# Last cross-attention: softmax sums kept in 128 rows by 64 columns, one reciprocal, spread by products

## The chip, the cores and the metric

The kernel runs on all 8 cores of one Trainium2 chip. Each core computes 256 of the 2048 output tokens (2 batch entries of 1024 tokens) from its own copies of the inputs, and the cores exchange nothing. The metric is the device time of the slowest core, in microseconds (us).

## The reference

Two blocks run one after the other on tokens of width 256, with 16 heads of 16. The first is a cross-attention to 64 context tokens over all 1024 tokens. The second has self-attention, a cross-attention to the same 64 context tokens, and a feed-forward layer. The change is in the second cross-attention:

```python
Q = (q_in @ qw + qb).reshape(Bq, Lq, H, DH)          # H = 16, DH = 16
K = (k_in @ kw + kb).reshape(Bq, Lk, H, DH)          # Lk = 64 context tokens
V = (v_in @ vw + vb).reshape(Bq, Lk, H, DH)
scores = jnp.einsum('bqhd,bkhd->bhqk', Q, K) / np.sqrt(DH)
attn = jax.nn.softmax(scores, axis=-1)
out = jnp.einsum('bhqk,bkhd->bqhd', attn, V).reshape(Bq, Lq, D)
x = x + (out @ ow + ob)
# then: xn = ada_ln(x, ...); x = x + gelu(xn @ ffn_w1 + b1) @ ffn_w2 + b2
```

## The kernel before

Each engine has its own program in one block, and the order on every engine is written out by hand; semaphores join them. Work that is not split between the cores (first cross-attention, keys and values) covers all 1024 tokens; the rest covers the core's own 256 tokens, in two halves of 128 (`for i in range(OB)`).

The second cross-attention works on 8 pairs of heads p (`NP = 8`). Keys of a pair (2 heads by 64 context tokens) fill the 128 partitions, and the own 256 tokens lie along the free axis. Its steps:

- The maxima of the scores are found on VectorE (L1205), turned by TensorE (L873) and copied by ScalarE (L1418).
- `weights_own(p)` (L866, three products) writes the transposed scores of pair p; the product of L901 subtracts the maxima. Two pairs share a PSUM bank, so that there are four steps u = 0 to 3. Pairs 0, 2, 4 and 6 have their L866 products done ahead.
- ScalarE takes each bank through one exponential of 512 columns (L1421), four in all, into `probs`, and adds to `cexp_done`.
- `sum_own(d)` (L881) waits for two of these exponentials and multiplies four pairs by `ones_pair`, of 32 columns: each sum comes out 16 times, once in the row of every head dimension (128 rows by 256 tokens). `attend_own(d)` (L889) multiplies the same `probs` by the values `vbd`. Both write 32 rows a pair, in four strips of the array.
- TensorE's order is: u = 0, 1, 2, `sum_own(0)`, u = 3, `attend_own(0)`, `sum_own(1)`, `attend_own(1)`, four filler products, projection.
- VectorE runs three rounds of reciprocal (L1211) and product (L1214): for d = 0 over 256 tokens, for d = 1 over tokens 0 to 127 and then 128 to 255.
- `project_own` (L825) projects each half of the tokens, and VectorE adds it to `x_tok` (`own_sum`, L1219), takes the statistics (L1223, L1227, L1229), has GpSimd take the root (L334) and centres the half (`own_centre`, L1233). TensorE turns it (L820), and the feed-forward layer follows (L929, L939).

`keep_clock(n, k)` (L573) issues n products of 512 columns into bank k whose result nobody reads.

A product of fp32 operands stands in the trace as two weight loads and two matmuls, one of float32r operands as one of each: the four products of one `sum_own` are eight rows, the three of `weights_own` three.

The GpSimd program, in order, has after the values of the cross-attention (L420) the bias of L348 (`own_biased`), then the issues of the two 1 MB feed-forward weight loads (L430 into the buffer of `xT`, L432 into that of `xh`), the second behind the landing of the second group's maxima in `qm` (`sa_max_in[1]`).

Of the kernel before, what the change touches and what calls it, by code (L numbers as in the profile page):

```python
# [44 lines left out]
MOVED, MET = (0, 1, 0), (0, 0, 1)  # L45
MAX_ROW = len(MOVED) * PAIR


# [19 lines left out]
def build(nc, t, out):  # L68
    with ExitStack() as ctx:
# [80 lines left out]

        spreading = xh[:, QB:TB, :]
        q_masked = probs[:, 0:NP // 2].rearrange("p a n -> p (a n)").rearrange("p (l e s n) -> p l e s n", l=2, e=2, s=DB)
        sa_probs = probs[:].rearrange("p a n -> p (a n)").rearrange("p (r j n) -> p r j n", r=4, j=HG)
# [3 lines left out]
        def bank(c, k):  # L157
# [6 lines left out]

        FILL_HALF, FILL_STEMS, FILL_PADS, FILL_ROWS, FILL_BLANK, FILL_SUMS, FILL_SPREADS, FILL_ONES = range(1, 9)
        blank_made, fills_made, ones_in = sem("blank_made"), sem("fills_made"), sem("ones_in")
        ctx_step, ctx_hat_ready, ctxT_full, ctxT_ready = (
# [31 lines left out]
            sem("cs_full"), sem("cmax_done"), sem("cmaxT_full"), sem("cmaxT_ready"), sem("cst_full"), sem("cexp_done"))  # L199
        csum_full, cpv_full, crec_done, cout_ready, co_full = (  # L200
            sem("csum_full"), sem("cpv_full"), sem("crec_done"), sem("cout_ready"), sem("co_full"))
        ln2_step, ln2_root, xh2_ready, xT2_full, xT2_ready = (
# [52 lines left out]
        SO_BANKS = (J_BANKS[JOB["out", 1] % len(J_BANKS)], T_BANKS[3])  # L255
        OWN_PV_BANKS, OWN_SUM_BANKS = (2, 0), (3, 1)

# [71 lines left out]
        def _(pool):  # L329
# [94 lines left out]
            pool.wait_ge(xh_ready[0], 2)  # L424
            add_rows("L1_xcond_sa_ob", 0, OB, own_biased)

            pool.wait_ge(v_full[0], 2)
# [21 lines left out]
        def _(pe):  # L449
# [421 lines left out]
            for i in range(OB):  # L871
                pe.wait_ge(cmax_done, (i + 1) * DB)
                nc.tensor.transpose(ps[0:H, i, 0:P], negmax[:, 0, i, :], ident).then_inc(cmaxT_full, 1)  # L873
                for p in FIRST_WEIGHTS[i]:
                    weights_own(p)
            def sum_own(d):

                pe.wait_ge(cexp_done, PB // 2 * (d + 1))
                for k in range(PB):
                    q = d * PB + k  # L880
                    last = nc.tensor.matmul(ps[32 * k:32 * k + 32, OWN_SUM_BANKS[d], 0:OWN], ones_pair,  # L881
                                            probs[:, q // 2, q % 2 * OWN:(q % 2 + 1) * OWN], start=True, stop=True)
                last.then_inc(csum_full, 1)

            def attend_own(d):

                for k in range(PB):
                    q = d * PB + k
                    last = nc.tensor.matmul(ps[32 * k:32 * k + 32, OWN_PV_BANKS[d], 0:OWN], vbd[:, 1, q, :],  # L889
                                            probs[:, q // 2, q % 2 * OWN:(q % 2 + 1) * OWN], start=True, stop=True)  # L890
                last.then_inc(cpv_full, 1)


            pe.wait_ge(vbd_ready, 2)
            for u in range(NP // 2):
                for p in (2 * u, 2 * u + 1):
                    if p not in FIRST_WEIGHTS[p // PB]:
                        weights_own(p)
                    if p == 0:
                        pe.wait_ge(cmaxT_ready, OB)  # L900
                    last = nc.tensor.matmul(ps[:, 4 + u, p % 2 * OWN:(p % 2 + 1) * OWN], pick[:, p, :], maxT[:, 0, 0:OWN], start=False, stop=True)  # L901
                last.then_inc(cst_full, 1)
                if u == 2:
                    sum_own(0)
            attend_own(0)
            sum_own(1)
            attend_own(1)
            keep_clock(4, 7)
            for i in range(OB):
                pe.wait_ge(cout_ready, i + 2)  # L910
                project_own(w_ca[:, 3], aT, i, 4 + i, co_full)
# [33 lines left out]
        def _(dve):  # L945
# [256 lines left out]
            for i in range(OB):  # L1202
                for d in range(DB):
# [3 lines left out]
                                            AX.X, ALU.max, negate=True).then_inc(cmax_done, 1)  # L1207
            for n, (d, first, last) in enumerate(((0, 0, OB), (1, 0, 1), (1, 1, 2))):
                own = slice(first * P, last * P)
                dve.wait_ge(csum_full, d + 1)  # L1210
                nc.vector.reciprocal(attn[:, d, own], ps[:, OWN_SUM_BANKS[d], own]).then_inc(crec_done, 1)  # L1211
                dve.wait_ge(crec_done, n + 1)
                dve.wait_ge(cpv_full, d + 1)
                nc.vector.tensor_tensor(aT[:, d, own], ps[:, OWN_PV_BANKS[d], own], attn[:, d, own],  # L1214
                                        ALU.mult).then_inc(cout_ready, 1)
            dve.wait_ge(own_biased, 2)
# [43 lines left out]
        def _(act):  # L1260
# [140 lines left out]
            for i in range(OB):  # L1401
                act.wait_ge(aT_full, i + 2)
                nc.scalar.activation(aT[:, 1, i * P:(i + 1) * P], ps[:, T_BANKS[i], 0:P], ACT.Copy).then_inc(aT_ready, 1)
            for i in range(OB):
                act.wait_ge(x2T_full, i + 1)
# [13 lines left out]
            for u in range(NP // 2):  # L1419
                act.wait_ge(cst_full, u + 1)  # L1420
                nc.scalar.activation(probs[:, u, :], ps[:, 4 + u, :], ACT.Exp, scale=SCALE).then_inc(cexp_done, 1)  # L1421

            act.wait_ge(cexp_done, NP // 2)
# [71 lines left out]
```

## Time and profile before

| | |
|---|---|
| Median of 3 runs | 190.78 us (190.12 to 191.88) |
| Profiled execution, its own time | 189.95 us |
| Span of its slowest core (core 4) | 188.2 us |
| Spans of the 8 cores | 185.5 to 188.2 us |
| Mean granted TensorE clock of the cores | 0.973 to 1.000 of full speed |
| TensorE matmul busy | 174.3 us, 93% of the span, 1184 records |
| TensorE weight loads | 117.4 us, 62% |
| VectorE | 110.7 us, 59% |
| ScalarE | 86.0 us, 46% |
| GpSimd | 41.4 us, 22% |

The span runs from the first to the last instruction of a core; the time of an execution holds some launch time beside it. All times in the rows below are microseconds from the start of the span of core 4. The granted clock is a share of 2.4 GHz. A busy TensorE is partly busy with fillers, so its 93% is no measure of useful work. The duration of a matmul runs to the modelled end of its result, so neighbouring matmuls overlap in the trace; how fast they follow each other is read from their starts.

### The profile page before, as it was taken

To read this page: it belongs to the slowest core of one execution; us is meant where nothing else is said; L and a number is where in the kernel's file an instruction comes from. 1 tells how busy PE (TensorE), PEld (TensorE's weight loads), DVE (VectorE), ACT (ScalarE), POOL (GpSimd) and SP (SyncE) were. 2 spreads that over 40 slices of the span, in tenths; PEclk is the share of its full clock that TensorE was granted. 3 is DMA by queue.
4 is the path that set the end of the run, shared out by engine and by line. 5 is a ranking of instruction groups with operands and counts; after the bars stand their busy time and mean duration, and the time that the engine had idled before them with its cause. 6 is when DMAs were issued, how large, how long until landed. Compare 5 with 4: busy or idle time off the path is not lost.

```text
span 188.2 us, 3091 instructions; the slowest of 8 cores (185.5 to 188.2 us)
## 1 busy us (share of the span) xinstructions
PE 174.3 (93%) x1184; PEld 117.4 (62%) x1184; DVE 110.7 (59%) x257; ACT 86.0 (46%) x178; POOL 41.4 (22%) x53
## 2 busy tenths in 40 slices
PE   6488979999999999999897999999899999999994
PEld 2154566666676785568655556556345578757994
DVE  3634996355344757578987777877610137294690
ACT  5004594704363227422304666747689523441730
POOL 1310669300000202017756010000400191005000
PEclk9958999999999999999997899999999999999999
DMA  5999677994000001668874614000000000000001
GB/s 87 296 276 345 241 170 170 343 220 107 0 0 3 0 2 28 156 155 195 200 168 108 226 25 199 2 4 0 0 4 0 2 5 0 0 0 3 0 0 56
DMA packets 7311, 17.86 MB, mean 95 GB/s; under 512 B 1440, under 2 KB 2048, under 8 KB 6784
## 3 DMA queue, kind: packets, MB, share of 16 engines
q1 hardware_dynamic: 6928, 15.50, 31.2%
q0 software_dynamic: 288, 2.10, 3.2%
q8 instruction: 9, 0.15, 0.3%
q10 hardware_dynamic: 80, 0.07, 0.1%
q14 instruction: 6, 0.05, 0.1%
HBM read 9.48 MB, written 0.26 MB: 52 GB/s over the span
## 4 chain that ended last, share of the span: by engine, by line
PE 79%; DVE 11%; DMA 4%; issue 2%; ACT 1%; SPq 0%; DVEq 0%
PE ps L715 8%; PE ps L701 8%; PE ps L725 8%; PE ps L488 6%; PE ps L500 6%; DMA w_ada<-in_w_ada 4%; PE ps L929 4%; DVE negmax_half L1138 4%; PE ps L556 4%; PE ps L565 4%; PE ps L573 3%; PE ps L939 3%; PE ps L482 2%; PE ps L546 2%; PE ps L529 2%
## 5 line engine op out<-in xcount | busy, mean ns | idle before, releaser
L1138 DVE TENSOR_REDUCE negmax_half<-ps 128x1 f32<-128x512 f32 x64 | 40.2, 682 | 11.7 <-PE ps L701 11.4
L1394 ACT ACTIVATE probs<-ps 128x512 f32<-128x512 f32 x64 | 33.5, 599 | 20.3 <-PE ps L715 20.0
L701 PE MATMUL ps<-ka,qm 96*128 96x512 f32 x64 | 24.7, 454 | 0.9 <-issue 0.4
L715 PE MATMUL ps<-qm,ka 97*128 97x512 f32 x64 | 22.4, 440 | 1.2 <-issue 1.2
L701 PEld LDWEIGHTS ps<-ka,qm 96*128 96x128 f32 x64 | 12.5, 197 | 8.2 <-DVE negmax_half L1138 5.0
L725 PE MATMUL ps<-probs,w_ada 128*32 128x256 f32 x256 | 17.1, 385 | 0.0
L334 POOL TENSOR_TENSOR rstd<-spread,minus_half 128x4 f32<-128x4 f32 (+1 forms) x6 | 5.2, 867 | 54.2 <-DVE spread L982 39.3
L715 PEld LDWEIGHTS ps<-qm,ka 97*128 97x128 f32 x64 | 11.1, 197 | 8.1 <-issue 4.9
L1280 ACT ACTIVATE probs<-ps 128x512 f32<-128x512 f32 x16 | 8.5, 598 | 13.2 <-PE ps L521 13.2
L1000 DVE TENSOR_REDUCE negmax<-ps 128x16 f32<-128x1024 f32 x8 | 9.7, 1224 | 6.4 <-PE ps L500 6.1
L500 PE MATMUL ps<-kbd,qkT 128*128 128x512 f32 x48 | 12.1, 397 | 1.4 <-DVE qkT L992 1.4
L500 PEld LDWEIGHTS ps<-kbd,qkT 128*128 128x128 f32 x48 | 8.7, 188 | 4.4 <-issue 2.7
L573 PE MATMUL ps<-ka,pick 96*128 96x512 f32 x34 | 11.4, 422 | 0.0
L725 PEld LDWEIGHTS ps<-probs,w_ada 128*32 128x32 f32 x256 | 6.7, 109 | 7.4 <-ACT probs L1394 3.0
L1270 ACT ACTIVATE qkT<-ps,small 128x512 fp32r<-128x512 f32 x8 | 5.5, 685 | 12.7 <-PE ps L488 12.7
L1157 DVE RECIPROCAL rec_g<-ps 128x8 f32<-128x8 f32 x4 | 0.8, 208 | 14.5 <-PE ps L734 14.5
L348 POOL TENSOR_TENSOR x_tok<-x_tok,bc 128x512 f32<-128x512 f32 (+1 forms) x5 | 8.5, 1704 | 0.9 <-DVE w_kv L1233 0.5
L1264 ACT ACTIVATE xT<-ps,ada_b,ada_a 128x512 f32<-128x512 f32 x8 | 5.9, 772 | 5.7 <-PE ps L482 5.6
L580 PE MATMUL ps<-xT 128*128 128x512 f32 x8 | 6.8, 977 | 1.4 <-DVE xT L1058 1.4
L565 PE MATMUL ps<-w_sa,xT 128*128 128x256 f32 x32 | 8.2, 382 | 0.0
L439 POOL TENSOR_TENSOR ka<-xh,qkT 128x2048 fp32r<-128x2048 f32 x1 | 4.6, 4584 | 15.4 <-PE ps L725 15.4
L409 POOL TENSOR_TENSOR w_ada<-w_ada,bc 128x256 f32<-128x256 f32 x8 | 5.7, 731 | 10.1 <-ACT w_ada L1291 10.1
(168 smaller groups left out, 307.6 us busy)
## 6 DMA issues: line engine op xcount, KB each, us to landing
ka<-qkT SPq DMA_DIRECT2D x48, 128.0 KB, 2.4
w_ada<-in_w_ada SPq DMA_DIRECT2D x4, 512.0 KB, 8.3
qm<-probs SPq DMA_DIRECT2D x12, 128.0 KB, 2.4
x_tok<-in_x SPq DMA_DIRECT2D x2, 512.0 KB, 8.5
w_sa<-in_w_sa SPq DMA_DIRECT2D x1, 1024.0 KB, 15.3
w_ca<-in_w_ca SPq DMA_DIRECT2D x1, 1024.0 KB, 6.3
xT<-in_w POOLq DMA_DIRECT2D x1, 1024.0 KB, 5.3
xh<-in_w POOLq DMA_DIRECT2D x1, 1024.0 KB, 5.2
```

Of the source, the lines that this page charges most:

```text
L348: nc.gpsimd.tensor_tensor(rows, rows, bc[:, BROAD.index(name)].unsqueeze(1).to_broadcast([P, n, D]), ALU.add).then_inc(done, 1)
L488: last = nc.tensor.matmul(bank(c, 2 + o), w[:, d, o * P:(o + 1) * P], xT[:, d, c * CH:(c + 1) * CH], start=(d == 0), stop=(d == DB - 1))
L500: last = nc.tensor.matmul(bank(c, i % 2 * 2 + d), qkT[:, l, d, at:at + P], kbd[:, 0, r, d, :], start=(k == 0), stop=(k == len(PRODUCTS) - 1))
L565: last = nc.tensor.matmul(ps[:, SA_VALUE_BANKS[c][i // 2], i % 2 * D:(i % 2 + 1) * D], xT[:, d, at:at + P], w_sa[:, 2, d, :], start=(d == ...
L573: nc.tensor.matmul(ps[:, k, :], pick[0:MAX_ROW, 0, :], ka[0:MAX_ROW, 0, 0:CH], start=True, stop=True)
L701: nc.tensor.matmul(job_bank(("scores", u)), qm[0:MAX_ROW, g, hp, s, i * P:(i + 1) * P], ka[0:MAX_ROW, 2 * g + s, h * CH:(h + 1) * CH], sta ...
L715: nc.tensor.matmul(ps[:, T_BANKS[u % len(T_BANKS)], :].rearrange("p (e n) -> p e n", e=2), ka[0:MAX_ROW + 1, 2 * g + s, kb * P:(kb + 1) * ...
L725: last = nc.tensor.matmul(ps[32 * j:32 * j + 32, PV_BANK, 0:OWN], v_grp[:, kb, g * HG + j, :], sa_probs[:, step % 4, j, :], start=(kb == 0 ...
L1000: nc.vector.tensor_reduce(negmax[:, c, i, :], ps[:, k:k + 2, :].rearrange("p d (h k) -> p (d h) k", k=LK), AX.X, ALU.max, negate=True).the ...
L1138: nc.vector.tensor_reduce(negmax_half[:, h, g, n:n + 1], job_bank(("scores", u)), AX.X, ALU.max, negate=True).then_inc(sa_job_taken, 1)
L1280: nc.scalar.activation(probs[:, p, :], ps[:, WEIGHT_BANKS[c][p], :], ACT.Exp, scale=SCALE).then_inc(exp_done[c], 1)
L1394: nc.scalar.activation(to, ps[:, T_BANKS[u % len(T_BANKS)], :], ACT.Exp, scale=SCALE).then_inc(sa_exp_done, 1)
```

## The change

- `sum_own(first, n)` multiplies each pair by `own_summing` (32 columns, of which column 2p + e, and the same 16 higher, picks head e of pair p) and cuts the 256 tokens in four quarters of 64: quarter j goes to the strip of rows 32j to 32j + 31. All 8 pairs accumulate in one bank, 128 rows by 64 columns, in 32 products of 64 columns.
- TensorE's order is: u = 0 to 3 without a break; `sum_own(0, 4)`, `attend_own(0, 4)`, and then for each of the last two exponentials `sum_own` and `attend_own` of its two pairs; one filler; then it waits for the reciprocal.
- VectorE takes one reciprocal of 128 by 64 (`own_recips`).
- `scale_own(i)` spreads the reciprocals of half i over the 256 rows of outputs by four products of 64 columns, with `own_spreading` (128 by 128) as weights. Both halves are issued together, behind them two fillers, then the projections.
- ScalarE copies the attended values from PSUM to `pv_sb` (two copies of 128 by 256), ahead of the table load for Gelu. VectorE multiplies them by the spread reciprocals, half by half, 256 elements a row.
- GpSimd makes `own_summing` (one copy of 128 by 256) and `own_spreading` (four) between the bias of L348 and the issue of L430.

```diff
...
@@ -149,6 +150,10 @@
         recips = w_kv0[:, 1, 0:NC * P].rearrange("p (c n) -> p c n", c=NC)
 
         spreading = xh[:, QB:TB, :]
+
+        own_spreading = outT[:, 0, :].rearrange("p (j n) -> p j n", j=QUARTERS)
+        own_summing = outT[:, 1, 0:NP * PAIR].rearrange("p (q h) -> p q h", h=PAIR)
+        own_recips = w_q0[:, 0, 0:OWN // QUARTERS]
         q_masked = probs[:, 0:NP // 2].rearrange("p a n -> p (a n)").rearrange("p (l e s n) -> p l e s n", l=2, e=2, s=DB)
         sa_probs = probs[:].rearrange("p a n -> p (a n)").rearrange("p (r j n) -> p r j n", r=4, j=HG)
 
...
@@ -253,7 +259,7 @@
 
 
         SO_BANKS = (J_BANKS[JOB["out", 1] % len(J_BANKS)], T_BANKS[3])
-        OWN_PV_BANKS, OWN_SUM_BANKS = (2, 0), (3, 1)
+        OWN_PV_BANKS, OWN_SUM_BANK, OWN_SCALE_BANKS = (2, 0), 3, (1, 7)
 
         block = ctx.enter_context(nc.Block())
 
@@ -423,6 +429,13 @@
             last.then_inc(vbd_ready, 1)
             pool.wait_ge(xh_ready[0], 2)
             add_rows("L1_xcond_sa_ob", 0, OB, own_biased)
+
+            pool.wait_ge(o_full[1], 2)
+            nc.gpsimd.tensor_copy(own_summing, summing).then_inc(fills_made, 1)
+            for j in range(QUARTERS):
+                last = nc.gpsimd.tensor_copy(own_spreading[:, j, :].rearrange("p (h n) -> p h n", h=H),
+                                             ident[:, j * PAIR:j * PAIR + H].unsqueeze(2).to_broadcast([P, H, DH]))
+            last.then_inc(fills_made, 1)
 
             pool.wait_ge(v_full[0], 2)
             pool.wait_ge(v_full[1], 2)
@@ -873,22 +886,34 @@
                 nc.tensor.transpose(ps[0:H, i, 0:P], negmax[:, 0, i, :], ident).then_inc(cmaxT_full, 1)
                 for p in FIRST_WEIGHTS[i]:
                     weights_own(p)
-            def sum_own(d):
-
-                pe.wait_ge(cexp_done, PB // 2 * (d + 1))
-                for k in range(PB):
-                    q = d * PB + k
-                    last = nc.tensor.matmul(ps[32 * k:32 * k + 32, OWN_SUM_BANKS[d], 0:OWN], ones_pair,
-                                            probs[:, q // 2, q % 2 * OWN:(q % 2 + 1) * OWN], start=True, stop=True)
-                last.then_inc(csum_full, 1)
-
-            def attend_own(d):
-
-                for k in range(PB):
-                    q = d * PB + k
-                    last = nc.tensor.matmul(ps[32 * k:32 * k + 32, OWN_PV_BANKS[d], 0:OWN], vbd[:, 1, q, :],
-                                            probs[:, q // 2, q % 2 * OWN:(q % 2 + 1) * OWN], start=True, stop=True)
-                last.then_inc(cpv_full, 1)
+            def sum_own(first, n):
+
+                for p in range(first, first + n):
+                    for j in range(QUARTERS):
+                        at = p % 2 * OWN + j * (OWN // QUARTERS)
+                        last = nc.tensor.matmul(ps[PAIR * j:PAIR * j + PAIR, OWN_SUM_BANK, 0:OWN // QUARTERS],
+                                                own_summing[:, p, :], probs[:, p // 2, at:at + OWN // QUARTERS],
+                                                start=(p == 0), stop=(p == NP - 1))
+                if first + n == NP:
+                    last.then_inc(cnorm_full, 1)
+
+            def attend_own(first, n):
+
+                for p in range(first, first + n):
+                    last = nc.tensor.matmul(ps[32 * (p % PB):32 * (p % PB) + 32, OWN_PV_BANKS[p // PB], 0:OWN],
+                                            vbd[:, 1, p, :], probs[:, p // 2, p % 2 * OWN:(p % 2 + 1) * OWN],
+                                            start=True, stop=True)
+                if (first + n) % PB == 0:
+                    last.then_inc(cpv_full, 1)
+
+            def scale_own(i):
+
+                for d in range(DB):
+                    for j in range(2):
+                        last = nc.tensor.matmul(ps[:, OWN_SCALE_BANKS[i], d * P + j * (P // 2):d * P + (j + 1) * (P // 2)],
+                                                own_spreading[:, 2 * i + j, d * P:(d + 1) * P], own_recips,
+                                                start=True, stop=True)
+                last.then_inc(cnorm_full, 1)
 
 
             pe.wait_ge(vbd_ready, 2)
@@ -900,14 +925,21 @@
                         pe.wait_ge(cmaxT_ready, OB)
                     last = nc.tensor.matmul(ps[:, 4 + u, p % 2 * OWN:(p % 2 + 1) * OWN], pick[:, p, :], maxT[:, 0, 0:OWN], start=False, stop=True)
                 last.then_inc(cst_full, 1)
-                if u == 2:
-                    sum_own(0)
-            attend_own(0)
-            sum_own(1)
-            attend_own(1)
-            keep_clock(4, 7)
-            for i in range(OB):
-                pe.wait_ge(cout_ready, i + 2)
+            pe.wait_ge(fills_made, FILL_OWN + 1)
+            pe.wait_ge(cexp_done, PB // 2)
+            sum_own(0, PB)
+            attend_own(0, PB)
+            for u in range(PB // 2, NP // 2):
+                pe.wait_ge(cexp_done, u + 1)
+                sum_own(2 * u, 2)
+                attend_own(2 * u, 2)
+            keep_clock(1, 6)
+            pe.wait_ge(cnorm_step, 1)
+            for i in range(OB):
+                scale_own(i)
+            keep_clock(2, 6)
+            for i in range(OB):
+                pe.wait_ge(cnorm_step, i + 2)
                 project_own(w_ca[:, 3], aT, i, 4 + i, co_full)
 
 
@@ -1205,14 +1237,14 @@
                     nc.vector.tensor_reduce(negmax[:, 0, i, d * HB:(d + 1) * HB],
                                             ps[:, 4 + 2 * i + d, :].rearrange("p (h k) -> p h k", k=LK),
                                             AX.X, ALU.max, negate=True).then_inc(cmax_done, 1)
-            for n, (d, first, last) in enumerate(((0, 0, OB), (1, 0, 1), (1, 1, 2))):
-                own = slice(first * P, last * P)
-                dve.wait_ge(csum_full, d + 1)
-                nc.vector.reciprocal(attn[:, d, own], ps[:, OWN_SUM_BANKS[d], own]).then_inc(crec_done, 1)
-                dve.wait_ge(crec_done, n + 1)
-                dve.wait_ge(cpv_full, d + 1)
-                nc.vector.tensor_tensor(aT[:, d, own], ps[:, OWN_PV_BANKS[d], own], attn[:, d, own],
-                                        ALU.mult).then_inc(cout_ready, 1)
+            dve.wait_ge(cnorm_full, 1)
+            nc.vector.reciprocal(own_recips, ps[:, OWN_SUM_BANK, 0:OWN // QUARTERS]).then_inc(cnorm_step, 1)
+            dve.wait_ge(cpv_taken, DB)
+            for i in range(OB):
+                dve.wait_ge(cnorm_full, i + 2)
+                nc.vector.tensor_tensor(aT[:, :, i * P:(i + 1) * P], pv_sb[:, :, i * P:(i + 1) * P],
+                                        ps[:, OWN_SCALE_BANKS[i], 0:D].rearrange("p (d n) -> p d n", d=DB),
+                                        ALU.mult).then_inc(cnorm_step, 1)
             dve.wait_ge(own_biased, 2)
             def own_sum(i):
                 dve.wait_ge(co_full, i + 1)
@@ -1401,6 +1433,7 @@
             for i in range(OB):
                 act.wait_ge(aT_full, i + 2)
                 nc.scalar.activation(aT[:, 1, i * P:(i + 1) * P], ps[:, T_BANKS[i], 0:P], ACT.Copy).then_inc(aT_ready, 1)
+            act.wait_ge(fills_made, FILL_OWN)
             for i in range(OB):
                 act.wait_ge(x2T_full, i + 1)
                 nc.scalar.activation(x2T[:, :, i * P:(i + 1) * P], ps[:, 4 + i, 0:D].rearrange("p (d n) -> p d n", d=DB),
@@ -1419,6 +1452,9 @@
             for u in range(NP // 2):
                 act.wait_ge(cst_full, u + 1)
                 nc.scalar.activation(probs[:, u, :], ps[:, 4 + u, :], ACT.Exp, scale=SCALE).then_inc(cexp_done, 1)
+            for d in range(DB):
+                act.wait_ge(cpv_full, d + 1)
+                nc.scalar.activation(pv_sb[:, d, :], ps[:, OWN_PV_BANKS[d], 0:OWN], ACT.Copy).then_inc(cpv_taken, 1)
 
             act.wait_ge(cexp_done, NP // 2)
             nc.scalar.activation(silu[:, 1], silu[:, 0], ACT.Gelu)
```

## Rows read from the trace of the kernel before

**Rows 1.** The chain that ended last, 163.2 to 172.3 us (start, us, engine, line, count).

```profile
163.25 0.68 PE ps L881 x8
...
163.96 1.77 DVE w_q L1211
...
165.75 0.42 DVE w_p L1214
...
168.26 0.30 DVE w_p L1214
...
168.61 1.13 PE ps L825 x4
169.74 1.39 PE ps L573 x6
...
172.25 2.02 PE ps L929 x16
```

**Rows 2.** Busy time by stretch: us, PE, PEld, DVE, ACT, POOL, clock, DMA share.

```profile
163.20:168.66 5.46, 5.23 (x46) 2.79 (x46) 4.50 (x7) 2.68 (x5) 0.00 (x0) 1.00 0.00 0
```

**Rows 3.** Timeline of VectorE, 166.1 to 170.7 us (start, busy us, line, operation).

```profile
166.09 0.95 DVE L1211 RECIPROCAL w_q<-ps 128x128 f32<-128x128 f32 x1
...
168.66 0.42 DVE L1219 TENSOR_TENSOR x_tok<-ps,x_tok 128x256 f32<-128x256 f32 x1
...
170.66 0.40 DVE L1233 TENSOR_SCALAR w_kv<-x_tok,mv,rstd 128x256 f32<-128x256 f32 x1
```

**Rows 4.** Timeline of TensorE: closing products of the second and third pair.

```profile
162.28 0.40 PE L901 MATMUL ps<-maxT,pick 128*128 128x256 f32 x2
...
162.88 0.28 PE L901 MATMUL ps<-maxT,pick 128*128 128x256 f32 x1
```

**Rows 5.** Timeline of all engines, 162.0 to 166.6 us.

```profile
162.00 1.79 ACT L1421 ACTIVATE probs<-ps 128x512 f32<-128x512 f32 x3 [1.05 <-PE ps L901]
...
164.40 0.28 PE L901 MATMUL ps<-maxT,pick 128*128 128x256 f32 x1
...
164.61 0.64 PE L889 MATMUL ps<-probs,vbd 128*32 128x256 f32 x8
164.72 0.60 ACT L1421 ACTIVATE probs<-ps 128x512 f32<-128x512 f32 x1 [0.92 <-PE ps L901]
165.34 1.28 ACT L1424 ACT_TABLE_LOAD   x1
```

**Rows 6.** Timeline of TensorE: the first sums, all eight products.

```profile
163.25 0.64 PE L881 MATMUL ps<-probs,small 128*32 128x256 f32 x8
```

**Rows 7.** Timeline of TensorE: the first four of those eight alone.

```profile
163.25 0.42 PE L881 MATMUL ps<-probs,small 128*32 128x256 f32 x4
```

**Rows 8.** Timeline of TensorE at 39.5 us: sums of the first cross-attention.

```profile
39.54 1.08 PE L529 MATMUL ps<-probs,w_kv 128*32 128x128 f32 x32
```

**Rows 9.** The page, costliest groups: the shortest reciprocals.

```profile
L1157 DVE RECIPROCAL rec_g<-ps 128x8 f32<-128x8 f32 x4 | 0.8, 208 | 14.5 <-PE ps L734 14.5
```

**Rows 10.** Timeline of TensorE at 18.5 us: products of 64 columns.

```profile
18.52 1.07 PE L468 MATMUL ps<-ctxT,w_kv 128*128 128x64 f32 x8
```

**Rows 11.** Timeline of ScalarE at 19.6 us: the instruction that waited for them.

```profile
19.63 0.52 ACT L1300 ACTIVATE ktx<-ps,small 128x64 f32<-128x64 f32 x2 [0.44 <-PE ps L468]
```

**Rows 12.** Timeline of TensorE: fillers and the projection of the first half.

```profile
166.37 1.21 PE L573 MATMUL ps<-ka,pick 96*128 96x512 f32 x4
167.42 1.13 PE L825 MATMUL ps<-w_ca,w_p 128*128 128x256 f32 x4
```

**Rows 13.** Timeline of GpSimd, 28 to 112 us.

```profile
28.42 1.41 POOL L389 COPY xh<-small 128x256 f32<-128x256 f32 x4 [1.85 <-PE ps L482]
...
102.44 0.78 POOL L430 DMA_DIRECT2D xT<-in_w  x1
111.08 0.53 POOL L432 DMA_DIRECT2D xh<-in_w  x1 [7.86 <-DMA qm<-maxT_g]
```

**Rows 14.** Timeline of TensorE: the first self-attention weights of the second group.

```profile
113.43 0.72 PE L715 MATMUL ps<-qm,ka 97*128 97x512 f32 x2
```

More of the change, by code:

```diff
@@ L46 @@
 MAX_ROW = len(MOVED) * PAIR
+QUARTERS = P // PAIR
 VECS = (("cond_1024", 2), ("L0_xcond_bss_q", 4), ("L0_xcond_bss_kv", 4), ("L1_xcond_aff1_b", 4),
@@ L165, in build @@
         FILL_HALF, FILL_STEMS, FILL_PADS, FILL_ROWS, FILL_BLANK, FILL_SUMS, FILL_SPREADS, FILL_ONES = range(1, 9)
+        FILL_OWN = FILL_ONES + 2
         blank_made, fills_made, ones_in = sem("blank_made"), sem("fills_made"), sem("ones_in")
@@ L199, in build @@
             sem("cs_full"), sem("cmax_done"), sem("cmaxT_full"), sem("cmaxT_ready"), sem("cst_full"), sem("cexp_done"))
-        csum_full, cpv_full, crec_done, cout_ready, co_full = (
-            sem("csum_full"), sem("cpv_full"), sem("crec_done"), sem("cout_ready"), sem("co_full"))
+        cnorm_full, cpv_full, cpv_taken, cnorm_step, co_full = (
+            sem("cnorm_full"), sem("cpv_full"), sem("cpv_taken"), sem("cnorm_step"), sem("co_full"))
         ln2_step, ln2_root, xh2_ready, xT2_full, xT2_ready = (
```

## The prediction

> **What bounds the kernel now.** I read the chain that ended last first [rows 1]. From 163.2 us it does not run on TensorE but on VectorE: four sum products, then reciprocal, product, reciprocal, reciprocal, product, and only then the last projection. The granted clock is 1.00, 2.4 GHz, all through this stretch [rows 2], so nothing here is a matter of the clock. What counts is when `own_sum(0)` starts, the add of the first half, at 168.66 [rows 3]. Behind it statistics, root, `own_centre(0)` (170.66) and the turn follow, and the feed-forward products from 172.25 to the end [rows 1, 3]. The fillers of L573 in that part of the chain only fill. The second half is needed later: its `own_centre(1)` runs beside the first feed-forward products. So the reader should ask one thing of the change: when does `own_sum(0)` start? All else moves with it. Before, this add waits for VectorE itself, busy until 168.56 (168.26 + 0.30) [rows 1].
>
> **Weights and exponentials.** The closing products of the pairs come 0.60 apart (162.28, 162.88) [rows 4]. Without the break for `sum_own(0)` the fourth step closes at 163.48 instead of 164.40. An exponential starts 0.32 behind such a product (164.40 to 164.72), and the third ends at 163.79 (162.00 + 1.79) [rows 5]. The fourth then runs from 163.80 to 164.40, where it ended at 165.32: 0.92 gained. TensorE, however, no longer waits for it.
>
> **The sums.** TensorE goes from full-width weights to 32-column ones with 0.21 between starts (164.40 to 164.61) [rows 5], so the first sum starts at 163.69. A strip product is two records; four strips run abreast and make a round. For 256 columns a round takes 0.22 (eight records span 0.64 us, their first four 0.42) [rows 6, 7]. For 64 columns and 32-column weights no row exists. One end: the round of 128 columns, where 32 records span 1.08, the last being 0.27 long, so 0.026 a record and 0.105 a round [rows 8]; halving the columns may bring nothing. Other end: half of it, 0.053. I take 0.055, near the lower end, because the four starts of a round lie within 0.02 (0.42 against single records of 0.40) [rows 7], so that issue does not fill even the half round.
>
> The order now gives: `sum_own(0, 4)` 8 rounds, 0.44, to 164.13; `attend_own(0, 4)` 2 rounds of 0.215, to 164.56; `sum_own(4, 2)` 4 rounds, 0.22, to 164.78; `attend_own(4, 2)` again 0.43 although it fills only two strips, because the next sums need those strips, to 165.21; `sum_own(6, 2)` has its last start at 165.40. The waits for exponentials (163.8 and 164.4) are past by then: TensorE's backlog, not ScalarE, ends last. That the strips might run out of step gains nothing, since strips 0 and 1 carry all this work themselves.
>
> **Reciprocal.** The last of the eight records starts at about 163.51 (163.25, 0.24 to the second four, 0.02 to the last of them [rows 6, 7]), and VectorE at 163.96, 0.45 later, of which 0.215 are columns [rows 1]. With 64 columns 0.29 remain: start at 165.69. Its length: 1.76 for 256, 0.95 for 128, 0.21 for 8 elements [rows 1, 3, 9] is 0.14 + 0.0063 an element, so 0.545 for 64, to 166.24. Three reciprocals (1.77 + 0.95 + 0.95 = 3.67) become one.
>
> **Spreading, the added cost.** `scale_own(0)` is 8 records of 128-column weights and 64 columns. Exactly this shape stands at 18.5 us: 8 records in 1.07, of which the last is 0.28 long, 0.112 apart [rows 10], and the waiting engine starts 1.11 after the first [rows 10, 11]. These weight loads are not hidden behind 64 columns. With 0.05 for the semaphore and 0.03 for the first load, VectorE's product starts at 166.24 + 0.08 + 1.11 = 167.43 and takes 0.42 as the one of 128 by 256 before [rows 1], to 167.85. The filler ahead of it ends by about 166.3 and costs nothing.
>
> **The projection queues.** It may start at 167.90, but on TensorE `scale_own(1)` stands ahead of it (8 x 0.112 = 0.90, last start 168.02) and two fillers (0.24 each; four span 1.21 with 0.40 for the last and 0.1 for the change of width [rows 12]). So it starts at about 168.60. Its four records then run 0.22 apart and VectorE starts 0.45 behind the last: 168.60 + 0.65 + 0.45 = 169.70. Against 168.66 that is +1.04. The second half's product ends at 168.75 and its projection follows without a wait; its sum is ready before VectorE is free for it.
>
> **What is hidden.** ScalarE's two copies (at most 0.60 each, the price of 512 columns [rows 5]) have the values at about 164.8 and 166.1, done by 166.7, 0.7 before VectorE asks; a slow round moves both together. The Gelu table load (1.28) moves from 165.34 to about 166.7, ends at 168.0 and is wanted after 172. If that cover went, each 0.1 would cost 0.1. GpSimd's five copies take about 1.8 (four in 1.41) and push the issue of the first 1 MB load from 102.44 to about 104.2; the second waits for the maxima until 111.08 anyway [rows 13]. The first then lands some 5 us later, about 109.6, and could hold up the small transfer of the maxima. TensorE wants that at 113.43 [rows 14], 2.3 after it landed: no cost. The bounds of this term are 0 and, if the small transfer came 3 us late, 0.7.
>
> **Sum.** From the end of the second exponential (163.21 before and after [rows 1, 5]) to `own_sum(0)` the old path took 5.45. The new one: 2.19 for the rest of the weights and the backlog (to 165.40), 0.29 to VectorE, 0.55 reciprocal, 1.19 spreading (to 167.43), 1.17 until the projection starts (0.47 of it VectorE's product with its semaphore, 0.70 the queue), 1.10 projection: 6.49, so +1.04. On the profiled execution: span 188.2 + 1.04 = 189.2, its time 189.95 + 1.04 = 191.0. The median shown is 0.83 above that execution, so 190.78 + 1.04 = 191.8.
>
> **Rivals.**
> 1. *Slower by about 1%: the rounds of 64 columns are as long as those of 128.* The place is the three `sum_own` calls, 16 rounds, all of them in the backlog and on the path. At 0.105 each is 0.05 longer: +0.8, together +1.85, 192.6; with a term of the maxima or a pause at a change of width 193. It decides from 0.10 a round. For it: no row shows records closer than in [rows 8] for long. Against: the four starts within 0.02 [rows 7]. The Trainium skill ("TensorE: Matmul & The Clock Gate", section "Wait — 56ns, not 53.3ns?") says that starts never come closer than about 25 ns, however few the columns. By that a round would be 0.10 us and the kernel 0.7 us slower than my sum, nearly this case; the four starts within 0.02 us, on separate strips, do not agree with it.
> 2. *Weight loads hide in the spreading.* If 128-column loads ran under the 64 columns, `scale_own` would take 0.055 a record, the projection would start at about 167.7, and the sum would be +0.1: 190.9. The very shape stands at 0.112 [rows 10], only at another place.
> 3. *Clearly faster: the gain of the exponentials reaches the end.* If the queue did not hold back the last sums, they would end with the fourth exponential (164.45 + 0.2, -0.75), and together with rival 2 that gives +1.04 - 0.75 - 0.94 = -0.65, 190.1. Only an added error in the latencies makes it more than 1%. The strips 0 and 1 speak against it.
> 4. *No change*, the edit without effect: excluded as far as the order is written out; it would be 190.8.
>
> **How the numbers follow.** A change under 1% (1.9 us) cannot be told from none here. Forecast 191.8, chance 0.62. Rival 1: 0.2. Rival 2: 0.1. Rival 3: 0.05. The rest, 0.03, is a clock that falls in the new pauses. The median of three runs lies within about 0.5 of the true one by the spread of the runs before. Range: from rival 2 less the scatter, 190.6, to rival 1 with it, 193.0. Slower by more than 1% means over 192.7: half of rival 1 or more, some scatter above the forecast and the clock, 0.2. Faster by over 1% means under 188.9: 0.04. Within 1%: 0.76.
>
> **What would show it.** In the changed profile: the fourth exponential directly behind the third; the reciprocal of 128 by 64 about 0.55 long, starting 1.3 after the fourth exponential ends; L529-like records of 64 columns 0.014 apart (0.026 is rival 1); `scale_own` 16 records 0.112 apart; the projection starting 0.7 after the first product of VectorE ended, right behind the fillers; and `own_sum(0)` 6.5 after the end of the second exponential, where it was 5.45 (163.21 to 168.66). What would make me wrong: an idle TensorE between `attend_own` and `scale_own` longer than 0.3, a product on VectorE waiting for ScalarE's copy, or a late maximum at 113 us.

## The result and the profile after

| | before | changed |
|---|---|---|
| Median of 21 runs each | 190.14 us (189.02 to 194.15) | 191.71 us (190.72 to 194.64) |
| Ratio to before, 95% interval | | 1.0074 (1.0046 to 1.0101) |
| Forecast | | 191.8 us, 190.6 to 193.0 |

The changed kernel is 1.4 us slower (0.0074 x 190.14; interval 0.9 to 1.9), inside the 1% that the prediction gave the highest chance, and on the forecast side. The median of before over 21 runs is 0.64 below that of the 3 runs that the prediction had; so the measured time lies on the forecast, while the measured difference of 1.4 is larger than the forecast +1.04. The interval holds both, so whole times can't decide; the traces below can.

In some executions a core is held at a lower clock: the ratio leaves these out (the medians of all 21 differ by 1.57), and the profiled one of the changed kernel is among them, by its core 7, but from 150 to 180 us the granted clock is 1.00 on every core, so I use core 4, as before. This is its timeline from the four exponentials to the feed-forward products (start, busy us, engine, line, operation); L894 are the sums, L903 the values, L586 fillers, L913 the spreading, L838 the projection, L1241, L1245 and L1251 VectorE's reciprocal, products and adds; PEld rows are weight loads:

```profile
159.51 2.40 ACT L1454 ACTIVATE probs<-ps 128x512 f32<-128x512 f32 x4 [1.05 <-PE ps L926]
...
161.20 0.65 PE L894 MATMUL ps<-probs,outT 128*32 128x64 f32 x32
...
161.67 0.61 PE L903 MATMUL ps<-probs,vbd 128*32 128x256 f32 x8
...
162.34 0.30 PE L894 MATMUL ps<-probs,outT 128*32 128x64 f32 x4
...
162.54 0.39 PE L903 MATMUL ps<-probs,vbd 128*32 128x256 f32 x2
162.76 0.34 PE L894 MATMUL ps<-probs,outT 128*32 128x64 f32 x10
...
163.12 0.39 PE L903 MATMUL ps<-probs,vbd 128*32 128x256 f32 x2
163.23 0.56 DVE L1241 RECIPROCAL w_q<-ps 128x64 f32<-128x64 f32 x1 [5.40 <-PE ps L894]
...
163.44 0.50 PE L586 MATMUL ps<-ka,pick 96*128 96x512 f32 x1
163.55 0.38 ACT L1457 ACTIVATE pv_sb<-ps 128x256 f32<-128x256 f32 x1 [0.82 <-PE ps L903]
...
163.84 1.86 PEld L913 LDWEIGHTS ps<-w_q,outT 128*128 128x128 f32 x16 [0.22 <-DVE w_q L1241]
163.84 2.00 PE L913 MATMUL ps<-w_q,outT 128*128 128x64 f32 x16
163.95 1.28 ACT L1460 ACT_TABLE_LOAD   x1
165.06 0.42 DVE L1245 TENSOR_TENSOR w_p<-pv_sb,ps 128x256 f32<-128x256 f32 x1 [1.27 <-PE ps L913]
...
165.65 0.70 PE L586 MATMUL ps<-ka,pick 96*128 96x512 f32 x2
165.88 0.42 DVE L1245 TENSOR_TENSOR w_p<-pv_sb,ps 128x256 f32<-128x256 f32 x1 [0.40 <-PE ps L913]
...
166.19 1.89 PE L838 MATMUL ps<-w_ca,w_p 128*128 128x256 f32 x8
167.32 0.42 DVE L1251 TENSOR_TENSOR x_tok<-ps,x_tok 128x256 f32<-128x256 f32 x1 [1.02 <-PE ps L838]
...
169.32 0.40 DVE L1265 TENSOR_SCALAR w_kv<-x_tok,mv,rstd 128x256 f32<-128x256 f32 x1
```

The reader sees, in order: the four exponentials run as one group of 2.40, where [rows 5] had a gap of 0.92 ahead of the fourth; 32 sum records in 0.65; one reciprocal of 0.56 where the kernel before had three (of 1.77 and 0.95 in [rows 1] and [rows 3], and a third of 0.95); 16 spreading records in 2.00; VectorE's first product done at 165.48 and the projection starting only at 166.19, behind the two fillers of 165.65; the first-half add at 167.32. From the first exponential to that add it takes 7.81 (159.51 to 167.32), where before it took 6.66 (162.00 in [rows 5] to 168.66 in [rows 3]): +1.16, taken from unrounded starts. Behind the add nothing changed: `own_centre(0)` 2.00 later as before (170.66 in [rows 3]).

But 1.16 is not all. Ahead of the first exponential there are another 0.33 us, in a place that the prediction did not look at. TensorE turns the tokens (four records), and ScalarE copies them. First core 1 of the kernel before, then core 1 of the changed one:

```profile
153.08 0.65 PE L820 MATMUL ps<-small,x_tok 128*128 128x128 f32 x4
...
153.50 0.66 ACT L1406 ACTIVATE w_kv<-ps 128x256 f32<-128x256 f32 x2 [2.18 <-PE ps L820]
```

```profile
152.34 0.65 PE L833 MATMUL ps<-small,x_tok 128*128 128x128 f32 x4
...
153.10 0.66 ACT L1439 ACTIVATE w_kv<-ps 128x256 f32<-128x256 f32 x2 [2.51 <-PE ps L833]
```

The copy starts 0.42 behind the first turning record before and 0.76 after the change, and its idle time grows from 2.18 to 2.51. The only difference in ScalarE's program at this point is the new line `act.wait_ge(fills_made, FILL_OWN)`. It waits for the first of GpSimd's new copies, stands ahead of the wait for the tokens, and has been true for 50 us. GpSimd's copies ran at 101.7:

```profile
101.74 0.40 POOL L434 COPY outT<-w_kv 128x256 f32<-128x256 f32 x1
102.07 1.43 POOL L436 COPY outT<-small 128x256 f32<-128x256 f32 x4
103.45 0.78 POOL L443 DMA_DIRECT2D xT<-in_w  x1
111.92 0.53 POOL L445 DMA_DIRECT2D xh<-in_w  x1 [7.69 <-DMA qm<-maxT_g]
```

They span 1.76 (101.74 to 103.50) and stand ahead of the issue of the first weight load; the second still waits for the maxima, as in [rows 13].

I therefore cut the rest of the kernel by marks that every kernel has, read from the starts in the traces on all 8 cores (the table has the middle core):

- *turn*: from the last self-attention weights product but one to ScalarE's copy of the turned tokens;
- *head*: from the same product to the first exponential, so *turn* is a part of it;
- *sums*: from the first exponential to the first-half add;
- *tail*: from there to the last instruction.

Self-attention itself, first to last weights but one, takes 45.6 to 45.7 in both kernels on every core whose granted clock was 1.000, and up to 46.7 on others of 0.973 to 0.991 (48.1 on core 7 of the changed kernel, of 0.965); this, and like differences ahead of it, is the scatter of whole times. Of the marks, *sums* agrees between the cores of a kernel within 0.01, *turn* and *head* within 0.07, *tail* within 0.25.

| us | turn | head | sums | head + sums against before |
|---|---|---|---|---|
| before | 7.80 | 15.45 | 6.66 | |
| changed | 8.14 | 15.79 | 7.82 | +1.50 |
| wait_alone | 8.14 | 15.80 | 6.66 | +0.35 |
| wait_swapped | 7.80 | 15.45 | 6.66 | 0.00 |
| copies_alone | 7.80 | 15.46 | 6.66 | 0.01 |
| wait_moved | 7.80 | 15.45 | 7.82 | +1.16 |
| unbroken_alone | 7.80 | 15.45 | 7.09 | +0.43 |
| no_fillers | 8.14 | 15.80 | 7.36 | +1.05 |
| sums_first | 8.15 | 15.80 | 7.16 | +0.85 |
| spread_in_strips | 8.16 | 15.80 | 7.10 | +0.79 |
| all_four | 7.80 | 15.46 | 6.06 | -0.59 |

Tail is 19.5 to 19.7 in every kernel. The last column comes from rounded marks and is good to 0.01. The sum of the changed kernel, +1.50, lies in the measured 0.9 to 1.9.

### The profile page after: what moved, and what is told of

Same layout as the page of the kernel before. It is cut to its first block, busy times and chain, and to the rows that moved or that the text cites. A ratio compares the mean times of both kernels' runs of the same rounds, so it can differ in the third digit from the quotient of the medians.

```text
span 192.6 us, 3221 instructions; the slowest of 8 cores (186.8 to 192.6 us)
## 1 busy us (share of the span) xinstructions
PE 176.3 (92%) x1247; PEld 120.5 (63%) x1247; DVE 107.5 (56%) x254; ACT 86.7 (45%) x180; POOL 42.7 (22%) x58
## 4 chain that ended last, share of the span: by engine, by line
PE 80%; DVE 9%; DMA 5%; issue 2%; ACT 2%; SPq 0%; DVEq 0%; ACTq 0%
PE ps L728 9%; PE ps L714 8%; PE ps L738 8%; PE ps L501 6%; PE ps L513 6%; DMA w_ada<-in_w_ada 5%; PE ps L961 4%; DVE negmax_half L1170 4%; PE ps L569 4%; PE ps L578 4%; PE ps L971 3%; PE ps L586 3%; PE ps L559 2%; PE ps L542 2%; PE ps L495 2%
## 5 line engine op out<-in xcount | busy, mean ns | idle before, releaser
L714 PE MATMUL ps<-ka,qm 96*128 96x512 f32 x64 | 25.5, 468 | 0.9 <-issue 0.4
L728 PE MATMUL ps<-qm,ka 97*128 97x512 f32 x64 | 23.4, 456 | 1.2 <-issue 1.2
L714 PEld LDWEIGHTS ps<-ka,qm 96*128 96x128 f32 x64 | 13.1, 206 | 8.4 <-DVE negmax_half L1170 5.0
L728 PEld LDWEIGHTS ps<-qm,ka 97*128 97x128 f32 x64 | 11.6, 206 | 8.3 <-issue 4.9
L586 PE MATMUL ps<-ka,pick 96*128 96x512 f32 x33 | 11.3, 424 | 0.0
```

What stands on the lines that cost most here:

```text
L586: nc.tensor.matmul(ps[:, k, :], pick[0:MAX_ROW, 0, :], ka[0:MAX_ROW, 0, 0:CH], start=True, stop=True)
L714: nc.tensor.matmul(job_bank(("scores", u)), qm[0:MAX_ROW, g, hp, s, i * P:(i + 1) * P], ka[0:MAX_ROW, 2 * g + s, h * CH:(h + 1) * CH], sta ...
L728: nc.tensor.matmul(ps[:, T_BANKS[u % len(T_BANKS)], :].rearrange("p (e n) -> p e n", e=2), ka[0:MAX_ROW + 1, 2 * g + s, kb * P:(kb + 1) * ...
```

## The experiments

**Who costs the 0.33 ahead of the exponentials?** Theory: the second wait itself. Rival: GpSimd's copies, or the load that they delay. Three kernels tell them apart, and a fourth asks for the mechanism.

`wait_alone`, on the kernel before:

```diff
+            act.wait_ge(fills_made, FILL_ONES)
             for i in range(OB):
                 act.wait_ge(x2T_full, i + 1)
```

> The kernel before, with one more wait of ScalarE ahead of its first copy of the turned tokens, on a semaphore value reached 100 us earlier (the changed kernel has such a wait there). In the two profiles this copy starts 0.31 us behind the last turning product's record start in the kernel before and 0.64 in the changed one, and all behind it is 0.32 later. Theory (the second wait itself costs it): 0.64 here too, from the last self-attention weights but one to the first of the four exponentials 15.78 instead of 15.46 us, time ratio about 1.002. Rival (the wait is free, and the GpSimd copies or the later weight load cost the 0.32): 0.31, 15.46, ratio 1.000. First exponential to first-half sum 6.65 in both.

Measured: turn 8.14, head 15.80, sums 6.66; ratio 1.0034 (0.9992 to 1.0075). The marks decide; the interval of whole times also holds no change. Its rows on core 1 have the 0.76 of the changed kernel (152.39 to 153.15):

```profile
152.39 0.65 PE L820 MATMUL ps<-small,x_tok 128*128 128x128 f32 x4
...
153.15 0.66 ACT L1407 ACTIVATE w_kv<-ps 128x256 f32<-128x256 f32 x2 [2.51 <-PE ps L820]
```

`copies_alone`, on the kernel before: GpSimd's five copies of the change, and a wait for the first of them in mid self-attention:

```diff
                     if step == EARLY_TURN + 1:
+                        act.wait_ge(fills_made, FILL_ONES + 2)
                         act.wait_ge(aT_full, 1)
```

> The kernel before, with GpSimd's five copies of the change added and nothing that uses them; ScalarE waits for them in mid self-attention, where it is idle half of the time. Theory (copies and the load issued 1.8 us later are hidden): every mark of the kernel before, last weights but one to first exponential 15.46 us, first exponential to first-half sum 6.65, ratio 1.000. Rival (contention of GpSimd's copies or of the 1 MB load costs): self-attention from first to last weights over 45.6 us, or 15.78 behind it; ratio 1.002 or more.

Measured: all marks as before, self-attention 45.6 to 46.6 as in the kernel before (45.6 to 46.7), ratio 0.998 (0.9945 to 1.0015). The copies and the later load cost nothing that shows.

`wait_moved`, on the changed kernel: its wait taken from the copy of the tokens to the same place in mid self-attention.

> The changed kernel, with ScalarE's wait for GpSimd's first copy moved from the copy of the turned tokens to mid self-attention. Theory (the second wait cost 0.32): last weights but one to first exponential back to 15.46 us from 15.78, first exponential to first-half sum stays 7.82, so ratio to the kernel before about 1.006 (+1.17 us) where the changed one had 1.0074. Rival (the copies cost it): 15.78 and no change.

Measured: turn 7.80, sums 7.82; ratio 1.007 (1.0029 to 1.0111). The 0.33 are gone by the marks; the interval of whole times is too wide to see them.

`wait_swapped`, on the kernel before, the wait in the other order:

```diff
             for i in range(OB):
                 act.wait_ge(x2T_full, i + 1)
+                if i == 0:
+                    act.wait_ge(fills_made, FILL_ONES)
```

> The kernel before with the same extra wait as in the run of the wait alone, but written behind the wait for the turned tokens. In the changed kernel and in that run the trace has the wait for the tokens, the one that is really late, on a separate semaphore instruction and the long met one on the copy itself, and the copy starts 0.34 us behind the separate one. Theory (what costs is that the late wait stands on the separate instruction): if the order decides which wait goes there, the long met one now does so and the copy starts as in the kernel before, 7.80 us behind the last weights but one, first exponential at 15.45. Rival (any second wait costs 0.33): 8.14 and 15.79.

Measured: turn 7.80, head 15.45; ratio 0.9975 (0.9945 to 1.0005). The copy is back at 0.42 behind the first turning record (152.62 to 153.04):

```profile
152.62 0.66 PE L820 MATMUL ps<-small,x_tok 128*128 128x128 f32 x4
...
153.04 0.66 ACT L1408 ACTIVATE w_kv<-ps 128x256 f32<-128x256 f32 x2 [2.17 <-PE ps L820]
```

So the second wait ahead of this copy costs nothing if the late one is written first, and 0.33 us if it is written last. The traces also have the separate instruction that the expectation speaks of. On core 1 of `wait_alone` it stands at 152.81 and the copy starts at 153.15, 0.34 behind it; on core 1 of `wait_swapped` it stands at 150.54, long before the tokens are there, and the copy starts at 153.04.

Why the price is 0.34 at this copy stays open, because the same form is cheap elsewhere on the same engine. ScalarE's first copy of the maxima (L1418) has had two waits in this order all along, the long met one first and the late one last, and its second copy has one. Core 4 of the kernel before:

```profile
159.43 0.27 PE L873 MATMUL ps<-small,negmax 128*16 128x128 f32 x1
...
159.80 0.27 ACT L1418 ACTIVATE maxT<-ps 16x128 fp32r<-16x128 f32 x1 [2.56 <-PE ps L873]
...
160.38 0.28 PE L873 MATMUL ps<-small,negmax 128*16 128x128 f32 x1
...
160.69 0.27 ACT L1418 ACTIVATE maxT<-ps 16x128 fp32r<-16x128 f32 x1 [0.62 <-PE ps L873]
```

The first starts 0.37 behind its product and the second 0.31: here the second wait costs 0.06.

**Where do the 1.16 us between exponential and add come from?** Theory: TensorE's queue, in three pieces: values ahead of the last sums, 128-column weight loads in the spreading, and fillers ahead of the projection. Rivals: the exponentials or VectorE set the end.

`unbroken_alone`, on the kernel before:

```diff
                 last.then_inc(cst_full, 1)
-                if u == 2:
-                    sum_own(0)
+            sum_own(0)
             attend_own(0)
```

> The kernel before, with the fourth step of the weights ahead of the first sums and nothing else of the change. Theory (VectorE's reciprocals set the end, so an earlier fourth exponential is worth nothing and the first sums come later): first exponential to first-half sum 6.65 + 0.44 = 7.09 us, the fourth exponential 0.9 earlier. Rival (the exponentials set the end): 6.65 or less.

Measured: 7.09, as forecast; ratio 1.002 (0.9989 to 1.0051). Timeline of core 1:

```profile
158.22 2.39 ACT L1420 ACTIVATE probs<-ps 128x512 f32<-128x512 f32 x4 [1.04 <-PE ps L901]
...
159.91 0.64 PE L881 MATMUL ps<-probs,small 128*32 128x256 f32 x8
...
160.62 1.76 DVE L1210 RECIPROCAL w_q<-ps 128x256 f32<-128x256 f32 x1 [4.07 <-PE ps L881]
...
162.75 0.95 DVE L1210 RECIPROCAL w_q<-ps 128x128 f32<-128x128 f32 x1
...
163.94 0.95 DVE L1210 RECIPROCAL w_q<-ps 128x128 f32<-128x128 f32 x1
...
165.31 0.42 DVE L1218 TENSOR_TENSOR x_tok<-ps,x_tok 128x256 f32<-128x256 f32 x1
```

The four exponentials are one group, and the reciprocal starts 2.40 behind the first of them where it was 1.96 (162.00 to 163.96 in [rows 1, 5]). With the old reciprocals an early fourth exponential is worth nothing: this part of the change taken alone costs 0.43.

`no_fillers`, on the changed kernel: `keep_clock(2, 6)` behind the spreading is left out.

> The changed kernel without the two filler products between the spreading and the projection. Theory (TensorE's queue holds the projection back, my step of the queue): first exponential to first-half sum 7.82 minus 0.47, 7.35 us; ratio about 1.005. Rival (the projection waits for VectorE's product, fillers are hidden): 7.82. A third: the granted clock falls without them, seen as a clock below 1 behind the spreading and products at twice their length.

Measured: 7.36, ratio 1.0063 (1.0023 to 1.0104). The fillers stand on the path for 0.46. The clock does not fall without them: it is 1.00 from 150 to 180 us on every core.

`sums_first`, on the changed kernel:

```diff
             sum_own(0, PB)
-            attend_own(0, PB)
             for u in range(PB // 2, NP // 2):
                 pe.wait_ge(cexp_done, u + 1)
                 sum_own(2 * u, 2)
-                attend_own(2 * u, 2)
-            keep_clock(1, 6)
+            attend_own(0, PB)
+            attend_own(PB, PB)
```

> The changed kernel with all three calls of the sums ahead of all attended values, and without the one filler ahead of the spreading. Theory (TensorE's backlog of values ahead of the last sums sets the reciprocal): the last sum then waits for the fourth exponential only, reciprocal 2.95 us behind the first exponential's start where it was 3.72; the spreading follows the values at 3.66 where it was 4.33; first exponential to first-half sum 7.82 - 0.67 = 7.15. Rival (the exponentials or VectorE set it): reciprocal stays at 3.7.

Measured: 7.16 on all cores, and the reciprocal 2.95 behind the first exponential where it was 3.72. Only the marks are used, as it has just two whole times, 191.20 and 208.46. The run takes out a filler as well, so the 0.66 are the price of the values and that filler together; in the changed kernel the filler alone cost nothing, as the spreading started 0.05 behind the reciprocal's end (163.79 to 163.84).

`spread_in_strips`, on the changed kernel:

```diff
                     for j in range(2):
-                        last = nc.tensor.matmul(ps[:, ..., ...], own_spreading[:, 2 * i + j, d * P:(d + 1) * P], own_recips, ...)
+                        for s in range(QUARTERS):
+                            rows = slice(s * PAIR, (s + 1) * PAIR)
+                            last = nc.tensor.matmul(ps[rows, ..., ...],
+                                own_spreading[:, 2 * i + j, d * P + s * PAIR:d * P + (s + 1) * PAIR], own_recips, ...)
```

> The changed kernel with each spreading product of 128 weight columns cut in four of 32 weight columns, in four strips of the array; the same result, 64 records of half i where there were 16 for both. Theory (128-column weight loads pace the spreading at 0.112 a record, strips run four abreast at 0.058 a round as the sums of the changed kernel do): one half takes 0.47 us instead of 0.90, VectorE's first product starts 5.1 behind the first exponential instead of 5.55, first-half sum at 7.15 instead of 7.82. Rival (issue of 128 instructions more is the limit, or columns are): 5.55 or later, 7.8 or more.

Measured: 7.10, ratio 1.0023 (0.999 to 1.0056). VectorE's first product starts 5.15 behind the first exponential, where it was 5.55. Timeline of core 1:

```profile
163.22 0.56 DVE L1243 RECIPROCAL w_q<-ps 128x64 f32<-128x64 f32 x1 [5.39 <-PE ps L894]
...
163.86 1.10 PE L915 MATMUL ps<-w_q,outT 128*32 128x64 f32 x64
...
164.65 0.80 DVE L1247 TENSOR_TENSOR w_p<-pv_sb,ps 128x256 f32<-128x256 f32 x2 [0.87 <-PE ps L915]
...
164.89 0.73 PE L586 MATMUL ps<-ka,pick 96*128 96x512 f32 x2
```

64 records of 32 weight columns span 1.10, where 16 of 128 weight columns spanned 2.00; VectorE's two products follow without a gap. The same arithmetic, four times the instructions, half the time.

`all_four` puts together the edits of `sums_first`, `spread_in_strips`, `no_fillers` and `wait_moved`, on the changed kernel.

> The changed kernel with all sums ahead of all values, the spreading in strips, no fillers ahead of or behind it, and ScalarE's wait moved to mid self-attention. By the sum of my steps: reciprocal at 2.95 behind the first exponential, 0.56 long, spreading 0.47 a half from 3.57, VectorE's first product at 4.33 to 4.75, projection at 4.8, first-half sum at 6.0 where the kernel before has 6.65 and the changed one 7.82; last weights but one to first exponential 15.45. Against the kernel before -0.65 us, ratio 0.9966. Rival: ScalarE's second copy of the values (done at about 4.2) or a clock that falls without the fillers takes the gain back.

Measured: head 15.46, sums 6.06; ratio to the kernel before 0.9965 (0.9936 to 0.9994), median 189.46 against 190.16. In the marks it is 0.59 us faster than the kernel before and 2.1 faster than the changed one; the interval of whole times agrees, from 0.1 to 1.2 us faster than before. In *sums*, 0.66, 0.72 and 0.46 from the single edits would make 1.84; together they bring 1.75 (7.82 to 6.06), so they overlap little. Core 0:

```profile
158.57 2.39 ACT L1454 ACTIVATE probs<-ps 128x512 f32<-128x512 f32 x4 [1.05 <-PE ps L928]
...
160.26 1.19 PE L894 MATMUL ps<-probs,outT 128*32 128x64 f32 x64
...
161.27 1.05 PE L903 MATMUL ps<-probs,vbd 128*32 128x256 f32 x16
161.52 0.56 DVE L1241 RECIPROCAL w_q<-ps 128x64 f32<-128x64 f32 x1 [4.63 <-PE ps L894]
161.95 0.81 ACT L1457 ACTIVATE pv_sb<-ps 128x256 f32<-128x256 f32 x2 [0.98 <-PE ps L903]
...
162.13 1.10 PE L915 MATMUL ps<-w_q,outT 128*32 128x64 f32 x64
...
162.92 0.80 DVE L1245 TENSOR_TENSOR w_p<-pv_sb,ps 128x256 f32<-128x256 f32 x2 [0.85 <-PE ps L915]
163.40 1.59 PEld L838 LDWEIGHTS ps<-w_ca,w_p 128*128 128x128 f32 x8 [0.33 <-DVE w_p L1245]
...
164.64 0.42 DVE L1251 TENSOR_TENSOR x_tok<-ps,x_tok 128x256 f32<-128x256 f32 x1 [0.92 <-PE ps L838]
```

The reciprocal starts 2.95 behind the first exponential (it was 3.72 in the changed kernel), the values fill the time of the reciprocal, and the spreading starts 0.05 behind it. ScalarE's copies end at 162.76, 0.16 before VectorE's product: by these rows that is the next wait that would come onto the path.

## Why the prediction was right, and which step of it missed

- *What bounds the kernel*: right. The first-half add carries the rest with it; tail is the same in all kernels.
- *Weights and exponentials*: right. The fourth exponential ends 2.40 behind the start of the first, forecast 164.40 - 162.00 = 2.40.
- *The sums*: 32 records span 0.65 with about 0.22 for the last, so 0.014 a record and 0.055 a round, as forecast. Rival 1 (0.105) falls. The Trainium skill ("TensorE: Matmul & The Clock Gate", section "Wait — 56ns, not 53.3ns?") says that the starts of two matmuls never lie less than about 25 ns apart. The trace does not agree for products on separate strips: starts lie 0.014 us apart over a whole group. The strips did run out of step, as the four sum records of 162.34 between the values show, and the reciprocal came no sooner for it.
- *Reciprocal*: starts 3.72 behind the first exponential, forecast 3.69; 0.56 long, forecast 0.545.
- *Spreading*: VectorE's first product 1.27 behind the reciprocal, forecast 1.19. Rival 2 (hidden loads, 0.055 a record) falls: 16 records span 2.00, and their weight loads alone are busy for 1.86.
- *The projection queues*: right in mechanism, 0.46 of it fillers by `no_fillers`. The add starts 7.82 behind the first exponential, forecast 7.70.
- *What is hidden*: right for GpSimd (`copies_alone`), and for the table load and ScalarE's copies, which end at 163.93, 1.13 before VectorE's first product. **This is also the step that missed.** It priced the copies and the load and not the wait that guards them: the line `act.wait_ge(fills_made, FILL_OWN)` is in the diff, and the step listed nothing for it. It costs 0.33 on the path, between self-attention and the exponentials, about 8 us ahead of the rows from which I worked out this attention. Why it is 0.33 there, and 0.06 at the copy of the maxima, stays open.
- *Sum*: +1.04 forecast; +1.50 by the marks. 0.33 of the missing 0.46 is the wait and 0.12 are small errors: the start of the reciprocal (0.03), its length (0.02) and the spreading (0.08), while the way from VectorE's product to the projection (0.04 shorter) and from there to the add (0.03 longer) nearly cancel.
- *Rivals 3 and 4*: rival 3 falls, as the reciprocal starts 3.72 behind the first exponential and 1.32 behind the end of the fourth. `sums_first` shows what held it: with the values behind the sums the gain of the exponentials does reach the end, but the changed kernel has another order. Rival 4, no change, falls with the interval of the ratio and with the marks.

That 191.8 lies so close to 191.71 is in part luck: the three runs of before had a median 0.64 above that of 21, and this made up for the 0.46 that the sum missed. From 190.14 the same +1.04 gives 191.2.

## What to carry to other kernels

Of each wait that a change adds, ask not only when it is met but on which instruction it stands and in which order it is written beside the late one; the price of the same order was 0.33 us at one copy and 0.06 at another, so read it from the trace. When work is moved from one engine to another, read the receiving engine's order to the end: here VectorE lost 3.1 us of reciprocals (3.67 to 0.56) and the path still grew, because TensorE had values ahead of the sums, wide weight loads for 64 columns, and fillers where there was no longer a pause. Fillers belong to a pause, and a change that closes the pause has to take them along.

## What the runs showed of the hardware

- Two waits ahead of one instruction stand in the trace as a separate semaphore instruction with the wait written last, and the instruction itself with the one written first. With the long met wait written first, ScalarE's copy of the tokens starts 0.34 us behind the separate one on all 8 cores (turn 8.14 against 7.80). It is not a price of ScalarE or of the form: in the kernel before, where such a pair finds ScalarE idle, its exponentials of self-attention and its copy of the maxima mostly start 0.06 behind the separate one, the pair at about 64 us starts 0.37 behind it on every core, and nothing here shows what sets the difference. On VectorE the add of the changed kernel has a long met wait of its own (`own_biased`), and the chain of core 4 shows 0.06 from the separate instruction to its start:

```profile
167.26 0.02 DVEq L1250
167.28 0.04 issue
167.32 0.44 DVE x_tok L1251
```

- Products with 32 weight columns in four strips start 0.014 us apart for 32 records on end, and with 128 weight columns 0.115 apart, both on average and with 64 moving columns. Cutting the spreading's short, wide products in four strips took the group from 2.00 us to 1.10.
- A reciprocal of 128 by 64 takes 0.56 us; the line through 1.76, 0.95 and 0.21 for 256, 128 and 8 elements gives 0.545.
